# A masked graph-attention layer in float32: order of GpSimd work behind VectorE's masking, fewer checks, another division of the last normalizations

### What does this kernel compute?

```python
def _edge_scores(h, a_k):
    e = jnp.einsum('bid,bjd->bij', h * a_k[:, 0], h)
    return jax.nn.leaky_relu(e, negative_slope=0.2)

# x: (8, 1024, 128) float32, adj: (8, 1024, 1024) int32, here 0 or 1; a_0..a_3: (128, 1)
scores = jnp.where(adj == 1, e_0, NEG_INF)     # adj == 2, 3, 4 take e_1, e_2, e_3
alpha = softmax(scores, axis=-1)
h = einsum('bij,bjd->bid', alpha, x)
out = layernorm(x + h, axis=-1)                # eps 1e-5, no scale or shift
```

### What does the change do?

GpSimd makes the third staged mask only after tile 1 is masked (before, it didn't wait), and issues the second adding DMA after the four staged masks instead of between the second and the third. The low part of x (`x_lo`) waits until tile 5 of the batch is masked, and the low part of the second half of the next batch's u (`u_lo`) until tile 6 is. The row minima and row sums of all 64 tiles are kept, and the check runs twice over 32 tiles instead of eight times over 8. At the end, VectorE adds eps to the variances, GpSimd takes only the power, ScalarE normalizes the last group but one (with a shift that VectorE computes), and VectorE normalizes the last group in two pairs. SyncE reads the verdict before it waits for the last stores.

```diff
@@ -61,11 +61,12 @@
 
     TURN, REST = 2, 11
     MIX, BACK, NORM, STORE = 6, 11, 16, 18
-    CHECK = 1
+    CHECKED = 32
     END = G * (NG - 1) + STORE + 1
 
     LAST_G = NG - 1
     PAIR = 2 * P
+    LAST_RSTD = ((0, slice(0, G)), (1, slice(0, 2)), (1, slice(2, G)))
 
     LATE = G // 2
     MIX_ORDER = (0, 1, 4, 5, 6, 7, 2, 3)
@@ -108,18 +109,19 @@
...
-        negmax = sb("negmax", [P, PERIOD])
+        negmax = sb("negmax", [P, T])
...
-        rowsum = sb("rowsum", [P, PERIOD])
+        rowsum = sb("rowsum", [P, T])
...
+        shift = sb("shift", [P, G])
...
@@ -249,10 +255,15 @@
         x_t = x.rearrange("b (t p) d -> (b t) p d", p=P)
         adj_t = adj.rearrange("b (t p) n -> (b t) p n", p=P)
 
-        def general(eng, per_batch, per_tile):
+        def read_verdict(eng):
 
             eng.wait_ge(verdict_ready, 1)
-            rows = eng.value_load(verdict[0:1, 0:1])
+            return eng.value_load(verdict[0:1, 0:1])
+
+        def general(eng, per_batch, per_tile, rows=None):
+
+            if rows is None:
+                rows = read_verdict(eng)
             with eng.If(rows > 0):
                 with eng.Fori(0, B) as b:
                     if per_batch:
@@ -301,8 +312,9 @@
             for pair in range(2):
 
                 k = slice(2 * pair, 2 * pair + 2)
-                sp.wait_ge(normed_ready, LAST_G + 1 + pair)
+                sp.wait_ge(pair_normed, pair + 1)
                 sp.dma_start(out_g[LAST_G][:, k], normed[:, LAST_G % 2, k]).then_inc(last_stored, 16)
+            rows = read_verdict(sp)
             for slot in range(2):
                 sp.wait_ge(stored[slot], 16 * (LAST_G // 2) + 16)
             sp.wait_ge(last_stored, 16 * 3)
@@ -324,7 +336,7 @@
                 sp.sem_inc(g_done, 1)
 
             sp.sem_inc(g_done, 1)
-            general(sp, load_x, tile)
+            general(sp, load_x, tile, rows)
 
         @block.gpsimd
         def _(pool):
@@ -339,8 +351,8 @@
             def make_mask(t):
 
                 pool.wait_ge(staged[min(t, 2)], 16)
-                if t % 2:
-                    pool.wait_ge(masked_ready, t // 2 + 1)
+                if t:
+                    pool.wait_ge(masked_ready, min(t, 2))
                 nc.gpsimd.tensor_scalar(edges[:, t], adj_sb[:, t], -1.0, 1.0, ALU.add, ALU.mult).then_inc(mask_ready, 1)
 
             def add_edges(q):
@@ -356,14 +368,17 @@
             make_mask(0)
             add_edges(STAGED // 2)
             make_mask(1)
-            add_edges(STAGED // 2 + 1)
             make_mask(2)
             make_mask(3)
+            add_edges(STAGED // 2 + 1)
 
             def split_low_u(n, half):
 
                 cols = slice(half * HALF, (half + 1) * HALF)
                 pool.wait_ge(u_ready, 2 * n + half - 1)
+                if half:
+
+                    pool.wait_ge(masked_ready, TB * n - 1)
                 nc.gpsimd.tensor_tensor(u_lo[:, n % 2, cols], u_sb[:], u_hi[:, n % 2, cols].bitcast(F32),
                                         ALU.subtract).then_inc(u_lo_ready, 1)
 
@@ -392,29 +407,30 @@
                     pool.wait_ge(mix_step, TB * (n - 1))
                 nc.gpsimd.tensor_scalar(x_hi[:, b], whole, 1.0, 0.0, ALU.mult, ALU.add).then_inc(x_hi_ready, 1)
                 pool.wait_ge(x_hi_ready, n + 1)
+
+                pool.wait_ge(masked_ready, TB * n + G + 2)
                 nc.gpsimd.tensor_tensor(x_lo[:, b], whole, x_hi[:, b].bitcast(F32), ALU.subtract) \
                     .then_inc(x_lo_ready, 1)
 
-            def find_rstd(g, nth, k):
+            def find_rstd(g, k):
 
                 b = g % 2
                 pool.wait_ge(moments_ready, G * g + k.stop)
                 if g >= 1:
 
-                    pool.wait_ge(normed_ready, g if g < LAST_G - 1 else g - 1)
+                    pool.wait_ge(normed_ready, g)
                 nc.gpsimd.tensor_scalar(negmean[:, b, k], moments[:, b, k, 0], -1.0, 0.0, ALU.mult, ALU.add) \
                     .then_inc(norm_step, 1)
                 nc.gpsimd.tensor_scalar(rstd[:, b, k], moments[:, b, k, 1], EPS, 1.0, ALU.add, ALU.mult) \
                     .then_inc(norm_step, 1)
-                pool.wait_ge(norm_step, 3 * nth + 2)
+                pool.wait_ge(norm_step, 3 * g + 2)
                 nc.gpsimd.tensor_tensor(rstd[:, b, k], rstd[:, b, k], minus_half[:, k], ALU.pow).then_inc(norm_step, 1)
 
-            def check_batch(n):
-
-                c = n * TB % PERIOD
-                most, sums = negmax[:, c:c + TB], rowsum[:, c:c + TB]
-                pool.wait_ge(masked_ready, (n + 1) * TB)
-                pool.wait_ge(probs_ready, (n + 1) * TB)
+            def check(n):
+
+                most, sums = negmax[:, n * CHECKED:(n + 1) * CHECKED], rowsum[:, n * CHECKED:(n + 1) * CHECKED]
+                pool.wait_ge(masked_ready, (n + 1) * CHECKED)
+                pool.wait_ge(probs_ready, (n + 1) * CHECKED)
                 nc.gpsimd.tensor_scalar(lifted[:], most, -BIG / 2, 1.0, ALU.is_lt, ALU.mult).then_inc(odd_step, 1)
                 nc.gpsimd.tensor_scalar(lowered[:], most, BIG / 2, 1.0, ALU.is_gt, ALU.mult).then_inc(odd_step, 1)
                 nc.gpsimd.tensor_scalar(uneven[:], sums, float(N), 1.0, ALU.is_lt, ALU.mult).then_inc(odd_step, 1)
@@ -426,7 +442,7 @@
 
             def norm(g):
                 b = g % 2
-                find_rstd(g, g, slice(0, G))
+                find_rstd(g, slice(0, G))
                 pool.wait_ge(norm_step, 3 * g + 3)
 
                 pool.wait_ge(stored[b], 16 * (g // 2) + 16)
@@ -446,16 +462,17 @@
                 g, at = divmod(s - NORM, G)
                 if at == 0 and 0 <= g < LAST_G - 1:
                     norm(g)
-                if s % TB == CHECK and TB <= s - CHECK <= T:
-                    check_batch(s // TB - 1)
+                if s in (CHECKED + 1, T + 2):
+                    check(s // CHECKED - 1)
                 if s % 2 == 0 and RA // 2 <= (s + AHEAD) // 2 < T // 2:
                     add_edges((s + AHEAD) // 2)
 
             steps(step)
 
-            find_rstd(LAST_G - 1, LAST_G - 1, slice(0, G))
-            find_rstd(LAST_G, LAST_G, slice(0, 2))
-            find_rstd(LAST_G, LAST_G + 1, slice(2, G))
+            for nth, (b, k) in enumerate(LAST_RSTD):
+                pool.wait_ge(raised, nth + 1)
+                nc.gpsimd.tensor_tensor(rstd[:, b, k], rstd[:, b, k], minus_half[:, k], ALU.pow) \
+                    .then_inc(last_rstd_ready, 1)
 
             def tile(n):
                 pool.wait_ge(g_moments_ready, n + 1)
@@ -738,7 +755,7 @@
                 if t >= 2:
 
                     act.wait_ge(turned_ready, 2 * (t - 1))
-                c = t % PERIOD
+                c = t
                 nc.scalar.activation(probs[:, t % 2], masked[:, t % 2], ACT.Exp, bias=negmax[:, c:c + 1],
                                      scale=-1.0, accum_out=rowsum[:, c:c + 1]).then_inc(probs_ready, 1)
 
@@ -796,6 +813,13 @@
             steps(step)
             copy_pair(0)
             copy_pair(1)
+            act.wait_ge(shift_ready, 1)
+
+            act.wait_ge(stored[0], 16 * ((LAST_G - 1) // 2) + 16)
+            for k in range(G):
+                ins = nc.scalar.activation(normed[:, 0, k], y[:, 0, k], ACT.Identity, bias=shift[:, k:k + 1],
+                                           scale=rstd[:, 0, k:k + 1])
+            ins.then_inc(normed_ready, 1)
 
             def copy_batch(b):
                 for half in range(2):
@@ -844,7 +868,7 @@
                         .then_inc(old_masked, 1)
 
             def mask_new(t):
-                J, slot, c = t % TB, t % 2, t % PERIOD
+                J, slot, c = t % TB, t % 2, t
                 new = slice(J * P, N)
                 if t == 0:
                     dve.wait_ge(first_leaky_ready, 1)
@@ -857,7 +881,7 @@
 
             def invert(g):
 
-                c = g * G % PERIOD
+                c = g * G
                 if g >= 1:
 
                     dve.wait_ge(y_ready, G * g)
@@ -962,29 +986,39 @@
                     for t in tiles:
                         stage(t)
 
-            def norm_last(g, nth, tiles):
-
-                dve.wait_ge(norm_step, 3 * nth + 3)
-
-                slot = g % 2
-                dve.wait_ge(stored[slot], 16 * (g // 2) + 16)
-                for k in tiles:
-                    ins = nc.vector.tensor_scalar(normed[:, slot, k], y[:, g % 2, k], negmean[:, g % 2, k:k + 1],
-                                                  rstd[:, g % 2, k:k + 1], ALU.add, ALU.mult)
-                ins.then_inc(normed_ready, 1)
+            def raise_variance(t, nth):
+
+                b, k = LAST_RSTD[nth]
+                dve.wait_ge(moments_ready, t + 1)
+                nc.vector.tensor_scalar(rstd[:, b, k], moments[:, b, k, 1], EPS, None, ALU.add).then_inc(raised, 1)
+
+            def norm_pair(pair):
+
+                dve.wait_ge(last_rstd_ready, 2 + pair)
+
+                dve.wait_ge(stored[1], 16 * (LAST_G // 2) + 16)
+                for k in range(2 * pair, 2 * pair + 2):
```

(29 more changed lines are left out.)

### What does the profiler show before the change?

The page is one execution under the profiler, slowest core; times in us unless marked ns, Lnnn a source line. Parts: engine busy times, 40 slices in busy tenths (PEclk is TensorE's granted clock), DMA queues, the critical chain, the costliest instruction groups (busy, mean ns, idle before and its releaser), DMA issues.

```text
span 267.8 us, 5015 instructions
## 1 busy us (share of the span) xinstructions
PE 252.9 (94%) x1557; PEld 210.5 (79%) x1557; DVE 240.2 (90%) x607; ACT 211.9 (79%) x385; POOL 217.3 (81%) x291
## 2 busy tenths in 40 slices
PE   7959999999999999999999999999999999999980
PEld 6848787888878877887878887897878887878760
DVE  0988989898889999899989999998889999999563
ACT  3578989797997979887897979888897979777610
POOL 5565967948899998899889998899889998967481
PEclk9997999999999999999999999999999999999997
DMA  6996996999689999899899999989898989810112
GB/s 179 306 132 211 171 186 155 90 218 158 124 146 209 175 180 152 126 228 181 158 161 198 171 175 146 160 213 175 171 162 190 143 130 181 96 42 4 39 42 80
DMA packets 30155, 41.23 MB, mean 154 GB/s; under 512 B 1968, under 2 KB 18352, under 8 KB 30128
## 3 DMA queue, kind: packets, MB, share of 16 engines
q0 software_dynamic: 8160, 15.73, 54.0%
q1 hardware_dynamic: 21824, 25.17, 27.5%
q10 hardware_dynamic: 144, 0.00, 0.0%
HBM read 37.75 MB, written 4.19 MB: 157 GB/s over the span
## 4 chain that ended last, share of the span: by engine, by line
PE 73%; DVE 12%; issue 7%; ACT 5%; DMA 1%; DVEq 0%; SPq 0%; ACTq 0%
PE turned L559 16%; PE S L535 16%; PE mix L586 8%; PE S L543 8%; PE mix L594 5%; PE mix L592 5%; PE mix L593 5%; DVE masked L854 3%; DVE probsT_lo L913 3%; ACT probs L742 2%; PE aux L625 2%; PE aux L496 2%; DVE masked L842 1%; PE S L586 1%; DMA x_sb<-in_x_dram 1%
## 5 line engine op out<-in xcount | busy, mean ns | idle before, releaser
L742 ACT ACTIVATE probs<-masked,negmax 128x1024 f32<-128x1024 f32 x64 | 73.4, 1147 | 10.2 <-DVE negmax L854 10.1
L559 PE MATMUL turned<-ident,probs 128*128 128x128 f32 x512 | 77.7, 276 | 3.3 <-DVE probsT_lo L913 1.5
L559 PEld LDWEIGHTS turned<-ident,probs 128*128 128x128 f32 x512 | 61.8, 142 | 21.6 <-issue 7.6
L854 DVE CUSTOM_DVE_ANT_0 masked<-leaky,edges,oldmin 128x896 f32<-128x896 f32 (+6 forms) x56 | 64.7, 1156 | 1.3
L734 ACT ACTIVATE leaky<-S 128x896 f32<-128x896 f32 (+7 forms) x63 | 40.9, 649 | 19.5 <-PE S L543 14.4
L913 DVE TENSOR_TENSOR probsT_lo<-turned,probsT_hi 128x512 fp32r<-128x512 f32 x64 | 43.8, 684 | 9.1 <-ACT probsT_hi L752 9.1
L828 DVE SCALAR_TENSOR_TENSOR leaky<-S,leaky 128x896 f32<-128x896 f32 (+7 forms) x63 | 45.7, 725 | 4.0 <-ACT leaky L734 3.9
L752 ACT CAST probsT_hi<-turned 128x512 fp32r<-128x512 f32 x64 | 38.4, 601 | 5.8 <-PE turned L559 5.5
L379 POOL TENSOR_TENSOR late_lo<-probsT,late_hi 128x512 fp32r<-128x512 f32 x30 | 40.7, 1357 | 2.5
L350 POOL DMA_DIRECT2D edges<-in_adj_dram x30 | 36.5, 1216 | 3.3 <-DMA edges<-no_edges 3.3
L842 DVE CUSTOM_DVE_ANT_0 masked<-S,edges 128x128 f32<-128x128 f32 (+6 forms) x56 | 38.0, 679 | 0.0
(11 more groups left out here) (92 smaller groups left out, 482.4 us busy)
## 6 DMA issues: line engine op xcount, KB each, us to landing
edges<-in_adj_dram POOLq DMA_DIRECT2D x30, 512.0 KB, 8.3
edges<-no_edges SPq DMA_DIRECT2D x28, 512.0 KB, 4.0
out_dram<-normed SPq DMA_DIRECT2D x15, 256.0 KB, 3.7
x_sb<-in_x_dram SPq DMA_DIRECT2D x7, 512.0 KB, 5.8
adj_sb<-in_adj_dram SPq DMA_DIRECT2D x2, 512.0 KB, 6.7
adj_sb<-in_adj_dram SPq DMA_DIRECT2D x1, 1024.0 KB, 9.0
x_sb<-in_x_dram SPq DMA_DIRECT2D x2, 256.0 KB, 3.3
out_dram<-normed SPq DMA_DIRECT2D x2, 128.0 KB, 2.2
```

Source lines behind the costliest of these rows:

```text
L559: mm = nc.tensor.transpose(turned[:, half, k * P:(k + 1) * P], probs[:, t % 2, j * P:(j + 1) * P], ident[:])
L742: nc.scalar.activation(probs[:, t % 2], masked[:, t % 2], ACT.Exp, bias=negmax[:, c:c + 1], scale=-1.0, accum_out=rowsum[:, c:c + 1]).then ...
L854: nc.vector.tensor_tensor_reduce(masked[:, slot, new], leaky_cols(J, J * P, N), edges[:, t % RA, new], -BIG, oldmin[:, slot:slot + 1] if J ...
```

### How fast was the old version?

| | |
|---|---|
| time, median of 3 runs (lowest, highest) | 269.82 us (268.53, 271.88) |
| profiled execution: its own time, its span | 269.93 us, 267.8 us |
| busy share of the span: TensorE matmul, VectorE, ScalarE, GpSimd | 94%, 90%, 79%, 81% |
| chain that ended last: TensorE, VectorE, "issue", ScalarE, DMA | 73%, 12%, 7%, 5%, 1% |
| ScalarE's exponential waiting for VectorE's row minimum | 10.1 us in total |
| GpSimd, low part of late probabilities, mean of 30 | 1357 ns |

### Did it help?

The kernel now needs 1.2% less time.

The kernel after takes 266.84 us (median of 6 runs, 266.32 to 267.19) against 269.58 us before (6 runs, 268.53 to 271.88): a ratio of 0.988, 95% interval 0.9835 to 0.9925. It is 2.7 us faster. The profiled execution's span fell from 267.8 to 264.2 us; the execution profiled before took 269.93 us and the one after 266.32 us, the fastest of its six, so the spans differ by 3.6 us where the medians differ by 2.7.

What follows compares the result with a forecast made beforehand. The prediction took TensorE to bound mid-kernel (busy 118.06 of 119 us). It summed savings of 2.3 us in the batches, 1.2 at the start and 1.3 at the end to 4.8 us, so 265.0 us, range 261.5 to 268.5.

Steps and rivals of the forecast that it cites:

- That TensorE takes most of what VectorE gains: Mid-kernel, 131 to 250 us: TensorE busy 118.06 of 119 us, so about 2 us of visible idleness is left, whatever VectorE does.
- That a part of the collisions only moves: Middle batches: some 3 us of VectorE lost per batch to GpSimd collisions, some of which only move to the late splits.
- the term of 2.3 us: Batches: fewer GpSimd and VectorE collisions save 0.3 us in each of five batches and 0.8 us in the first two together.
- The start, 1.2 us: Start: the third staged mask slowed tile 1's masking by 1.4 us, with the exponential waiting; moving it saves 1.2 us.
- The end, 0.5 us: Final normalization: only the power left on GpSimd and four tiles on ScalarE save 0.5 us.
- The verdict, 0.8 us: After VectorE's last operation: reading the verdict while stores land takes perhaps 0.8 us from the 3.8 us left.
- The forecast slower case: Next batch's scores: delayed low u misses 0.8 us of slack by 1 us in seven batches, giving 272 us; slower 0.04.

### Why was the prediction right, and where its terms were off?

The kernel became 2.7 us faster in the median (269.58 to 266.84 us) where 4.8 us had been forecast, inside the range of 261.5 to 268.5 us and within 2%. The saving is little more than half of the one forecast: the mechanism in the middle and at the start held, the reading of the end did not, and the sum was helped by a gain in the last batch that it had not counted.

**The main cause.** GpSimd operations and the masking of the new columns on VectorE hold each other up, and the change moves three of them away from the masking. With only the two new waits (low x until tile 5 is masked, low u until tile 6 is) the middle batches went from 30.42 to 30.13 us, exactly as with the whole change, and the time was 1.0 to 1.2 us shorter. With only the start changed (the third mask made after tile 1 is masked, the second adding DMA behind the four masks) the kernel was 1.1 to 1.3 us faster, and with both together 2.2 us of the 2.7. Fewer checks alone gave a ratio of 0.9991 (0.9953 to 1.003), the new end alone 0.999 (0.9951 to 1.003) and 0.56 us in its trace.

**That TensorE takes most of what VectorE gains: right.** The prediction read from TensorE's 118.06 busy us in the 119 from 131 us on that little could be had in the middle. VectorE's busy time fell by 5.5 us in that window, the batches by 0.29 us each. That TensorE sets the length is shown by the kernel after with two of its matmuls a group left out (four of 0.23 us a batch), whose middle batches fell from 30.13 to 29.4 us; only one stayed at 30.39 us, and there late splits met the maskings of two tiles.

**That a part of the collisions only moves: right.** In the kernel after, the masking of 256 columns takes 1.21 us (undisturbed 0.48), as the late split started just ahead of it, and that of 128 columns 1.04 us, where the kernel before had 0.38. With the masking of 896 columns (1.61 us for 1.15 in that batch) some 1.9 us of masking are still lost a batch, after 3.2 before (1.78 for 0.65, 2.56 for 0.48); 3 us had been estimated.

**The middle: the term of 2.3 us was 0.3 us for each of five batches and 0.8 us for the first two.** The five batches gave 1.1 us in all (1.5 forecast), since one of them had been short already. The last batch had been given nothing and gave 1.1 us up to its last masking, but 0.5 us of that was handed back behind it: from the last masking to the last residual it takes 12.64 us before and 13.13 after, and in the chain TensorE has 9.9 us of it before and 12.6 after: its queued matmuls were still to do. The kernel with the two waits alone, whose end is as before, shows the same (20.63 us from the last masking to the end where 20.18 were seen).

**The start, 1.2 us: mechanism right, size right in the times, but what it gave and what the first two batches gave overlap.** The third mask ran beside the masking of tile 1, which the exponential waited for. The masking fell from 2.61 to 1.15 us and the second exponential started at 15.13 instead of 16.60 us. At the masking of tile 7 VectorE was 2.0 us ahead (33.46 against 35.47), at that of tile 8 only 0.9 (37.93 against 38.83). This row of the kernel after, VectorE's leaky relu of tile 8, shows why:

```profile
36.53 1.23 DVE L852 SCALAR_TENSOR_TENSOR leaky<-S,leaky 128x1024 f32<-128x1024 f32 x1 [1.47 <-ACT leaky L751]
```

VectorE waited 1.47 us for scores that TensorE hadn't finished. The start and the first two batches together gave 1.4 us where 1.2 + 0.8 had been forecast, and 0.5 of that was luck: in batch 1 of the kernel before, the high part of x met the masking of 640 columns (2.29 us), which the change doesn't control. The kernel with the start and the waits alone had this collision too (2.30 us, a batch of 31.29 us), the six others not.

**The end, 0.5 us: near in size, not in its reason.** From the last residual to the end of the verdict it takes 3.75 us before and 3.40 after, and the kernel with the new end alone was 0.56 us shorter behind its last masking. The prediction had the last two of VectorE's eight normalizations wait for three small GpSimd operations. They lost nothing to them: the eight ran in 2.12 us without a gap, as the last power ended at 262.83 us, just ahead of the seventh. What went is the work on four tiles, now done by ScalarE; the wait for a power is new, 0.33 us.

**The verdict, 0.8 us: the step that failed.** The prediction saw 3.8 us between VectorE's last operation and the end of the span, and gave 0.8 of them to reading the verdict while the stores land. 3.7 us are left after. SyncE did come to its end sooner, 2.0 us behind the verdict instead of 2.9, but it isn't SyncE that ends last. GpSimd's DRAIN, one of the last instructions of its program, starts 1.0 us behind the verdict before and 0.9 after, lasts 2.53 us in both, and the span ends 0.2 us behind it. The same 2.53 us stand in all eight traces, and SyncE gets there 0.6 us ahead of its end before and 1.5 us after. So the 3.8 us are a path of GpSimd's, which the earlier read doesn't touch.

**The forecast slower case didn't come.** Low u, held until tile 6 is masked, could have come after TensorE wants it. In the kernel after, that of the second half ended at 123.53 us (121.76 + 1.77) in the batch that starts at 98.64 us, and TensorE began the next batch's first scores at 124.19 us without a wait. 0.7 us of slack were left, where 0.8 had been estimated.

**The difference of the spans (3.6 us) is larger than that of the times (2.7 us).** The profiled execution of the kernel before took 269.93 us, 0.35 more than the median, that of the kernel after 266.32 us, 0.5 less. Batch 0 varies with what GpSimd operation meets which masking: in the four kernels with the old start it lasted 27.93, 27.87, 29.02 and 29.59 us; with both the new start and the waits it lasted 27.02 and 27.05, but 27.93 in the kernel with fewer matmuls. In six executions each, the times of the kernel before spread over 268.53 to 271.88 us, those of the kernel after over 266.32 to 267.19. That the collisions of batch 0 make this spread is likely from these rows, but single executions don't prove it.

The rule behind this stands in the Trainium skill, "SBUF — State Buffer", section "Who interferes with whom": a VectorE instruction with two SBUF inputs contends with a GpSimd instruction that reads SBUF, and the one that comes second is blocked. The traces agree on which instructions collide: the masking of the new columns (leaky scores and edges, both in SBUF) took 2.61 us instead of 1.15 beside a GpSimd mask, while the masking of 640 old columns, whose scores come from PSUM, took 0.81 us in the kernel before although it began at 27.56 us within low x (26.09 us, 2.15 us long), and the same 0.81 us in the kernel with the new end alone, at 29.18 us, where GpSimd stood idle. That the second one is blocked can't be read from the starts that the profile shows: VectorE's 2.61 us began at 13.94 us and GpSimd's mask at 14.10.

### What carries over to other kernels?

Before counting what a freed engine gives, look at the busy row of the engine beside it: VectorE's busy time fell by 5.5 us in a 119 us window and the batches there only 0.29 us each, as TensorE was already at 118 of 119. Where VectorE and GpSimd both read SBUF, a short wait that puts a GpSimd operation behind the sensitive instruction cost nothing here, as GpSimd was off the path and 0.7 us of slack were left, but follow the operations queued behind it, since they inherit the collision. An earlier start in one batch is worth what is still there at the next marker (2.0 us at tile 7, 0.9 at tile 8), so sum up at markers and not at the instruction that was shortened. Before taking time from the stretch behind the last result, look at which engine's last instruction ends it: here SyncE was made 0.9 us quicker, and GpSimd's DRAIN of 2.53 us ended the span as before.

### What did the runs show of the hardware that was not expected?

The masking can be held through two GpSimd operations in a row. In the kernel before, 256 columns (0.48 us undisturbed) started with low u and ended only behind the late split that followed it:

```profile
122.51 2.56 DVE L854 CUSTOM_DVE_ANT_0 masked<-leaky,edges,oldmin 128x256 f32<-128x256 f32 x1
```

```profile
122.53 1.68 POOL L367 TENSOR_TENSOR u_lo<-u_sb,u_hi 128x512 fp32r<-128x512 f32 x1
123.78 1.02 POOL L377 TENSOR_SCALAR late_hi<-probsT 128x512 fp32r<-128x512 f32 x1
```

Low u ends at 124.21 us, the split at 124.80, the masking at 125.07.

Who is held can't be foretold from the starts that the profile shows. In the kernel before and in two others with the old start, VectorE's masking of tile 1 began 0.16 to 0.17 us ahead of GpSimd's third mask and took 2.61 to 2.64 us instead of 1.15. In the kernel with only the two waits it began 0.25 us ahead and took 1.15 us, and the mask was the one held (1.81 us instead of 1.04). But in batch 1 of the kernel before VectorE began 0.32 us ahead of the high part of x and was held all the same (2.29 us instead of 0.88).
